# Folding the last residual into TensorE's sum, sharing the last norms and casts, and another path for the first norm factors

### What is the reference?

```python
x = L0_attn_z                                    # (1, 2048, 128) float32
x = x + 0.5 * ffn(layernorm(x), w_gate, w_up, w_down)
x = x + attention(layernorm(x), ...)             # 16 heads of 64, softmax over 2048 keys
x = x + 0.5 * ffn(layernorm(x), w_gate, w_up, w_down)

def layernorm(x):  return (x - mean(x)) / sqrt(var(x) + 1e-5)
def ffn(x, ...):   h = silu(x @ (w_gate/127).T) * (x @ (w_up/127).T); return h @ (w_down/127).T
```

### What does the change do?

- The two tiles of the residual are multiplied with the identity into the banks of the last attention product, ahead of the transposes of that product, and the product is accumulated on top. The statistics read the banks; VectorE copies the sums to `X` afterwards.
- The second of the last two tiles is centred by VectorE and scaled by ScalarE, the first stays with VectorE. Of the two casts of the transposed tiles ScalarE keeps one and VectorE takes one. The high and low passes of the last hidden chunks are interleaved.
- The first block's norm factor is a root on ScalarE and a reciprocal on VectorE, in place of a power on GpSimd, and the first block is normed by VectorE in place of ScalarE.
- `fkT` and `fvT` are cleared by VectorE in place of GpSimd, with a semaphore of their own.
- The filling matmuls are fewer, and the four lists have another order.

```diff
-WARMING = 28
-WARM_STEP = 7
-WARM_END = 13
-WARM_LAST = 3
+WARMING = 16
+WARM_STEP = 6
+WARM_END = 8
+WARM_LAST = 1
...
 SCALAR_BEFORE = each(
-    "norm0 0", "cast 0", "T0 0", "cast 1", "H0 0", "cast 2", "T0 1", "cast 3", "H0 1", "H0 2", "norm0 2", "H0 3",
+    "sq 0", "T0 0", "cast 0", "cast 1", "H0 0", "cast 2", "cast 3", "T0 1", "H0 1", "H0 2", "norm0 2", "H0 3", "H0 4",
...
 VECTOR_BEFORE = each(
-    "ln0 0", "ln0 1", "ln0 2", "T0 0", "norm0 1", "ln0 3", "H0 0", "T0 1", "H0 1", "H0 2", "wvT 0", "H0 3", "H0 4",
+    "ln0 0", "rs 0", "norm0 0", "ln0 1", "T0 0", "ln0 2", "norm0 1", "H0 0", "ln0 3", "T0 1", "H0 1", "H0 2", "wvT 0",
...
 POOL_BEFORE = each(
-    "ln0 0", "ln0 1", "bk 0", "ln0 2", "ln0 3", "bv_fo 0", "HP0 3", "HP0 4", "HP0 5", "ln1 0", "HP0 6", "ranges 0",
+    "ln0 1", "bk 0", "ln0 2", "ln0 3", "bv_fo 0", "HP0 3", "HP0 4", "HP0 5", "ln1 0", "HP0 6", "ranges 0", "HP0 7",
...
-            fill(nc.gpsimd.memset(fkT[:, :, :], 0.0), 7)
-            fill(nc.gpsimd.memset(fvT[:, :, :, :], 0.0), 8)
...
+                elif what == "sq":
+
+                    act.wait_ge(cleared, 1)
+                    act.wait_ge(stats_ready, 1)
+                    nc.scalar.activation(deviation[:, :], meanvar[:, 0:TPB, 1], ACT.Sqrt, bias=eps[:, 0:1]
+                                         ).then_inc(deviation_ready, 1)
+                    nc.scalar.activation(warm[:, 1:2], ident[:, 0:1], ACT.Silu)
...
-            nc.scalar.activation(warm[:, :], ident[:, 0:1], ACT.Silu)
+            nc.scalar.activation(warm[:, 0:1], ident[:, 0:1], ACT.Sqrt)
...
-            for u in range(OWN_TILES):
-                act.wait_ge(tile_turned, u + 1)
-                nc.scalar.copy(XT[:, P * u:P * (u + 1)], tile_banks[u][:, 0:P]).then_inc(tile_hi, 1)
+            act.wait_ge(last_centred, 1)
+            act.wait_ge(factors_ready, len(FACTORS))
+            nc.scalar.activation(XN[:, 1, :], XC[:, :], ACT.Copy, scale=rstd[:, 1:2]).then_inc(last_normed[1], 1)
+            act.wait_ge(tile_turned, 1)
+            nc.scalar.copy(XT[:, 0:P], tile_banks[0][:, 0:P]).then_inc(tile_hi[0], 1)
...
+                elif what == "rs":
+
+                    dve.wait_ge(deviation_ready, 1)
+                    link(nc.vector.reciprocal(rstd[:, 0:TPB], deviation[:, :]))
...
+            nc.vector.memset(eps[:, :], EPS).then_inc(cleared, 1)
+            nc.vector.memset(fkT[:, :, :], 0.0).then_inc(cleared, 1)
+            nc.vector.memset(fvT[:, :, :, :], 0.0).then_inc(cleared, 1)
...
             for u in range(OWN_TILES):
                 dve.wait_ge(last_out, u + 1)
-                nc.vector.tensor_tensor(X[:, u, :], sum_banks[u][:, 0:EMBED], X[:, u, :], ALU.add
-                                        ).then_inc(last_added, 1)
-            for u in range(OWN_TILES):
-                dve.wait_ge(last_added, u + 1)
-                last = nc.vector.bn_stats(stats[:, u, :], X[:, u, :])
+                last = nc.vector.bn_stats(stats[:, u, :], sum_banks[u][:, 0:EMBED])
             link(last)
             for u in range(OWN_TILES):
                 last = nc.vector.bn_aggr(meanvar[:, u, :], stats[:, u, :])
             last.then_inc(stats_ready, 1)
+            dve.wait_ge(stats_ready, len(NORMS))
+            nc.vector.tensor_scalar(XC[:, :], sum_banks[1][:, 0:EMBED], meanvar[:, 1, 0:1], None, ALU.subtract
+                                    ).then_inc(last_centred, 1)
+            for u in range(OWN_TILES):
+                nc.vector.tensor_copy(X[:, u, :], sum_banks[u][:, 0:EMBED]).then_inc(last_added, 1)
+            dve.wait_ge(last_added, OWN_TILES)
             dve.wait_ge(factors_ready, len(FACTORS))
-            for u in range(OWN_TILES):
-                nc.vector.tensor_scalar(XN[:, u, :], X[:, u, :], meanvar[:, u, 0:1], rstd[:, u:u + 1],
-                                        ALU.subtract, ALU.mult).then_inc(last_normed, 1)
+            nc.vector.tensor_scalar(XN[:, 0, :], X[:, 0, :], meanvar[:, 0, 0:1], rstd[:, 0:1],
+                                    ALU.subtract, ALU.mult).then_inc(last_normed[0], 1)
+            dve.wait_ge(tile_turned, OWN_TILES)
+            nc.vector.tensor_copy(XT[:, P:2 * P], tile_banks[1][:, 0:P]).then_inc(tile_hi[1], 1)
...
+            for u in range(OWN_TILES):
+                nc.tensor.matmul(sum_banks[u][:, 0:EMBED], ident[:, :], X[:, u, :], start=True, stop=False)
             pe.wait_ge(u_normalised, BLOCKS)
...
                 nc.tensor.matmul(sum_banks[u][:, 0:EMBED], every(UT, u), GG[:, EMBED * (BLOCKS - 1):EMBED * BLOCKS],
-                                 start=True, stop=True).then_inc(last_out, 1)
+                                 start=False, stop=True).then_inc(last_out, 1)
...
+            high_passes(0)
+            high_passes(1)
+            pe.wait_ge(tile_lo, OWN_TILES)
+            low_passes(0)
+            high_passes(2)
+            low_passes(1)
+            low_passes(2)
```

More of the change, by code:

```diff
@@ L93 @@
 TENSOR_BEFORE = each(
[L94 to L98, removed]
@@ L99 @@
-    *maxima(0, 12, 13), "qp 5", *maxima(0, 13, 15), "V 2", *maxima(0, 15, 16), "G 0", *maxima(1, 0, 1), "G 1",
-    *maxima(1, 1, 2), "nm 0", "qp 6", *maxima(1, 2, 4), "scores 0", *maxima(1, 4, 8), "scores 1")
-SCALAR_BEFORE = each(
[5 rows of a table removed]
-VECTOR_BEFORE = each(
-    "ln0 0", "ln0 1", "ln0 2", "T0 0", "norm0 1", "ln0 3", "H0 0", "T0 1", "H0 1", "H0 2", "wvT 0", "H0 3", "H0 4",
[L109 to L112, removed]
+    "T0 0", "warm 0", "H0 0", "H0 1", "T0 1", "H0 2", "H0 3", "H0 4", "T0 2", "MH 0", "wvS 0", "H0 5", "D0 0", "H0 6",
@@ new lines @@
+    "H0 7", "T0 3", "ranges 0", "H0 8", "MH 1", "D0 1", "H0 9", "H0 10", "T1 0", "scales 0", "MH 2", "H0 11", "TQ 0",
+    "D0 2", "qp 0", "K 0", "D0 3", "T1 1", *maxima(0, 0, 2), "qp 3", *maxima(0, 2, 3), "K 1", *maxima(0, 3, 4), "V 0",
+    "bout 0", "c 0", *maxima(0, 4, 5), "T1 2", *maxima(0, 5, 7), "qp 1", *maxima(0, 7, 8), "K 2", "V 1", "T1 3",
+    "qp 4", *maxima(0, 8, 10), "K 3", *maxima(0, 10, 12), "qp 2", "V 3", "qp 7", *maxima(0, 12, 14), "qp 5",
+    *maxima(0, 14, 15), "V 2", *maxima(0, 15, 16), "G 0", *maxima(1, 0, 2), "G 1", "qp 6", "nm 0", *maxima(1, 2, 4),
@@ L113 @@
+    "scores 0", *maxima(1, 4, 8), "scores 1")
+SCALAR_BEFORE = each(
[5 rows of a table added]
+VECTOR_BEFORE = each(
[3 rows of a table added]
+    *maxima(0, 0, 1), "ln1 3", *maxima(0, 1, 3), "K 1", *maxima(0, 3, 5), "norm1 3", "c 0", *maxima(0, 5, 7), "K 2",
+    *maxima(0, 7, 11), "K 3", *maxima(0, 11, 16), "shift 0", *maxima(1, 0, 2), "nm 0", *maxima(1, 2, 8))
 POOL_BEFORE = each(
[3 rows of a table removed]
[3 rows of a table added]
 AFTER = each("ln2 0")
 NO_BANK = ("values", "X1", "norm0", "norm1", "ln0", "ln1", "ln2", "H0", "HP0", "bv_fo", "scores", "warm",
-           "xb", "shift", "tallest")
+           "xb", "shift", "sq", "rs", "tallest")
@@ L253, in build @@
         OUT = sb("OUT", [P, OWN_TILES, EMBED])
+        XC = sb("XC", [P, EMBED])
         stats = sb("stats", [P, TILES, 6])
@@ L261, in build @@
         ones = sb("ones", [P, P])
-        warm = sb("warm", [P, 1])
+        warm = sb("warm", [P, 2])
         minus_half = sb("minus_half", [P, TPB])
+        eps = sb("eps", [P, 1])
+        deviation = sb("deviation", [P, TPB])
         w_t = sb("w_t", [P, 2, HIDDEN], F16)
@@ L356, in build @@
         const_ready = sem("const_ready")
+        cleared, deviation_ready = sem("cleared"), sem("deviation_ready")
         dve_chain, pool_chain = sem("dve_chain"), sem("pool_chain")
@@ L385, in build @@
             sem("last_turned"), sem("last_copied"), sem("last_out"), sem("last_added"))
-        last_normed, tile_turned, tile_hi, tile_lo = sem("last_normed"), sem("tile_turned"), sem("tile_hi"), sem("tile_lo")
+        last_centred, last_normed = sem("last_centred"), [sem(f"last_normed{u}") for u in range(OWN_TILES)]
+        tile_turned, tile_lo = sem("tile_turned"), sem("tile_lo")
+        tile_hi = [sem(f"tile_hi{u}") for u in range(OWN_TILES)]
         last_gate, last_up, last_silu, last_hidden = (
@@ L467, in _ @@
             sp.dma_start(fqT[:, :, :], fcq).then_inc(fc_in["fqT"], 16)
-            sp.wait_ge(const_ready, 7)
+            sp.wait_ge(cleared, 2)
             for a in range(2):
@@ L472, in _ @@
             sp.dma_start(bo_row[:, :], fco_b.rearrange("(o d) -> o d", o=1)).then_inc(fc_in["fo"], 16)
-            sp.wait_ge(const_ready, 8)
+            sp.wait_ge(cleared, 3)
             for a in range(2):
@@ L769, in _ @@
                 if (what, i) == ("H0", NTB * HC - 1):
-                    nc.scalar.activation(warm[:, :], ident[:, 0:1], ACT.Exp)
+                    nc.scalar.activation(warm[:, 0:1], ident[:, 0:1], ACT.Exp)
             for t in range(EARLY, STEPS):
                 probabilities(t)
-            nc.scalar.activation(warm[:, :], ident[:, 0:1], ACT.Silu)
+            nc.scalar.activation(warm[:, 0:1], ident[:, 0:1], ACT.Silu)
             act.wait_ge(last_turned, 1)
```

(38 more changed lines are left out.)

### Where does the old version spend its time?

One profiled execution on the slowest core, in us unless ns is written; L12 is line 12 of the kernel. 1 busy time (PEld: TensorE's weight loads), 2 busy tenths in 40 slices (PEclk: granted clock), 3 DMA queues, 4 the chain that ended last, 5 costly groups with the idle time before them and its releaser, 6 DMA issues.

```text
span 205.0 us, 6008 instructions; the slowest of 8 cores (204.1 to 205.0 us)
## 1 busy us (share of the span) xinstructions
PE 195.8 (96%) x2397; PEld 133.8 (65%) x2397; DVE 155.1 (76%) x343; ACT 173.6 (85%) x239; POOL 160.4 (78%) x140
## 2 busy tenths in 40 slices
PE   7999999999989999999999999999999989999793
PEld 7975775755633566666666666666666657777692
DVE  2379985899999966866876786696686678889643
ACT  2359999599879999999989989989999997997611
POOL 7669889958979999999999999999999994000010
PEclk9999999999999999999999999999999999999999
DMA  5991000111100000000000000000000000000000
GB/s 139 250 200 18 3 2 5 26 26 41 45 19 0 5 3 0 3 4 0 5 0 3 0 4 3 0 3 0 3 2 5 3 0 4 3 0 5 3 0 26
DMA packets 11357, 4.41 MB, mean 22 GB/s; under 512 B 6849, under 2 KB 11074, under 8 KB 11330
## 3 DMA queue, kind: packets, MB, share of 16 engines
q1 hardware_dynamic: 10770, 3.51, 8.3%
q10 hardware_dynamic: 560, 0.52, 1.1%
HBM read 3.10 MB, written 0.13 MB: 16 GB/s over the span
## 4 chain that ended last, share of the span: by engine, by line
PE 78%; DVE 15%; issue 3%; ACT 3%; POOL 0%; DVEq 0%; POOLq 0%
PE banks L1252 12%; PE banks L1253 12%; PE banks L1092 12%; PE banks L1319 7%; PE banks L1323 7%; PE banks L1321 6%; PE banks L1331 6%; DVE pm L874 5%; PE banks L1139 4%; PE banks L1085 4%; PE banks L1074 2%; DVE Pl L986 1%; ACT work L762 1%; DVE KK L870 1%; ACT Ph L752 1%
## 5 line engine op out<-in xcount | busy, mean ns | idle before, releaser
L559 POOL TENSOR_TENSOR Pl<-work,Ph 128x1024 f16<-128x1024 f32 x52 | 108.7, 2127 | 0.9 <-ACT work L762 0.9
L874 DVE TENSOR_REDUCE pm<-banks 128x1 f32<-128x512 f32 x128 | 86.6, 689 | 25.9 <-PE banks L1092 25.3
L762 ACT ACTIVATE work<-banks,scales 128x1024 f32<-128x1024 f32 x63 | 69.7, 1112 | 1.3 <-PE banks L1253 1.3
L752 ACT ACTIVATE Ph<-banks,scales 128x1024 f16<-128x1024 f32 x59 | 65.9, 1117 | 5.4 <-PE banks L1253 5.2
L1319 PE MATMUL banks<-TT,Ph 128*128 128x65 f16 x512 | 57.7, 192 | 0.8 <-DVE fo_u L997 0.6
L1323 PE MATMUL banks<-TT,Pl 128*128 128x65 f16 x512 | 57.8, 194 | 0.0
L1321 PE MATMUL banks<-TT,Ph 128*128 128x64 f16 x512 | 57.6, 191 | 0.0
L1321 PEld LDWEIGHTS banks<-TT,Ph 128*128 128x128 f16 x512 | 47.2, 97 | 12.0
L1319 PEld LDWEIGHTS banks<-TT,Ph 128*128 128x128 f16 x512 | 48.1, 98 | 7.7 <-DVE fo_u L997 1.2
L1252 PE MATMUL banks<-QQ,KK 128*128 128x512 f16 x128 | 48.4, 378 | 0.9 <-ACT work L762 0.5
L1253 PE MATMUL banks<-QL,K 66*128 66x512 f16 x128 | 48.6, 380 | 0.0
(11 more groups left out here) (157 smaller groups left out, 254.8 us busy)
## 6 DMA issues: line engine op xcount, KB each, us to landing
X<-in_z SPq DMA_DIRECT2D x3, 256.0 KB, 7.0
fo_u<-in_fco SPq DMA_DIRECT2D x1, 512.0 KB
QQ<-QQ SPq DMA_DIRECT2D x16, 32.0 KB, 1.9
QL<-shift_parts SPq DMA_DIRECT2D x28, 0.5 KB, 2.0
fqT<-in_fcq SPq DMA_DIRECT2D x1, 260.0 KB, 4.7
fkT<-in_fck SPq DMA_DIRECT2D x2, 128.0 KB, 4.5
fvT<-in_fcv SPq DMA_DIRECT2D x2, 128.0 KB, 6.1
K<-KK SPq DMA_DIRECT2D x4, 64.0 KB, 2.0
```

The costliest lines, as they stand in the source:

```text
L559: nc.gpsimd.tensor_tensor(Pl[:, t % RING, :], Pf[:, t % FULL_RING, :], Ph[:, t % RING, :], ALU.subtract).then_inc(lo_ready, 1)
L752: nc.scalar.activation(Ph[:, t % RING, :].rearrange("p (k q) -> p k q", k=KPS), scores, ACT.Exp, scale=scales[:, 2:3])
L762: nc.scalar.activation(Pf[:, t % FULL_RING, :].rearrange("p (k q) -> p k q", k=KPS), scores, ACT.Exp, scale=scales[:, 2:3]).then_inc(exp_d ...
L874: return nc.vector.reduce_max(pm[:, block_ % 2, tile, chunk:chunk + 1], full, AXX)
```

### What were the times without the change?

| | us |
|---|---|
| median of 3 runs | 207.32 (206.9 to 207.33) |
| the profiled execution's own time | 207.05 |
| its span on the slowest core (core 0) | 205.0 |
| spans of all cores | 204.1 to 205.0 |
| PE busy / ACT / POOL / DVE | 195.8 / 173.6 / 160.4 / 155.1 |

### What happened to the run time?

The kernel needs nearly the same time, 0.36% less.

| | before | after |
|---|---|---|
| device time, median of 14 executions | 207.10 us (206.90 to 207.35) | 206.34 us (205.98 to 207.14) |
| ratio to before, 95% interval | | 0.9964 (0.9956 to 0.9972) |
| the profiled execution's own time / its longest span | 207.05 / 205.0 us | 206.75 / 204.6 us |

The change takes 0.76 us off where 1.9 us were forecast. Two stretches have changed, and each is measured from an event that is common to both kernels. "Landing" is the moment at which VectorE begins the statistics of the second block, which is when that block has arrived.

The account below looks back on a forecast made before the run. The start was bounded by filling matmuls holding TensorE, then VectorE's list until about 16 us; the end by its chain of adds, norms and filling. 207.3 - 0.9 (start) - 1.0 (end) = 205.4 us, range 204.3 to 206.6 us.

Parts of the forecast that it names:

- the filling at the start holds everything back: Start: 56 filling matmuls hold TensorE until 10.84 us, delaying the first transposes; 32 would end at about 7 to 8 us.
- VectorE's 1.29 us of idle time go: Start: VectorE idles 1.29 us before the first remainder; with the cast ready earlier, this idle time disappears.
- 0.9 us of this reach the end: Start: some of the 1.29 us is lost to new waits; 0.9 us carries through because TensorE is nearly full afterwards.
- 1.0 us come from the end: Last 10 us: dropped adds, side-by-side norms, shared casts and interleaved low passes together save 1.0 us.
- the dropped adds: End: adds leave the path, so the statistics start about 0.4 us sooner.
- the side-by-side norms: End: two norms, 0.60 us one behind the other, run side by side and save some 0.2 us more.
- the casts and interleaved passes: End: shared casts and interleaved low passes let the first hidden chunk start some 0.4 us sooner.
- the clock might fall with less filling: Between 7 and 13 us: idle TensorE's clock falls, first blocks' hidden products run at half speed, 208.3 us; slower: chance 0.05.

### Why was the prediction right in its direction and too large in its size?

The time fell inside the stated range (204.3 to 206.6 us), with faster as the likely side. The forecast point was 205.4 us and the measured median is 206.34 us: the gain was 0.76 us in place of 1.9 us. Both of its terms were too large: the start was put at 0.9 us and gave about 0.3 us, the end was put at 1.0 us and gave about 0.7 us. Times at the start are counted here from the landing of the second block of tokens, the moment at which VectorE begins its statistics.

- **That the filling at the start holds everything back, and that VectorE's 1.29 us of idle time go: right for the core that was read, not for all.** The first filling ends at 6.85 to 8.04 us in place of 9.57 to 10.84 us, the idle time is gone on every core, and the second block's remainder comes 5.76 us behind the landing of its data in place of 6.33 us (medians of the cores). But the 1.29 us were core 0's, with the latest end of the filling. The other cores had stood idle for 1.02 us or less, and on three of them no idle time shows. From landing to the first attention scores core 0 gains 1.10 us (49.78 to 48.68 us) and core 3, where the block had landed latest, loses 0.2 us (48.48 to 48.68 us). The slowest core counts, and after the change that is one on which the block lands late, so one core's idle time was not a measure of the gain.
- **That 0.9 us of this reach the end: wrong, and here the largest part was lost.** The forecast held that TensorE is nearly full from there on and would carry the gain. It read VectorE's list behind the landing as a list of fixed durations. One of them is no duration: the scaling of the 64x128 `wvT` tile is held until the GpSimd instruction in progress ends. In the kernel before it took 0.89 us on core 0, ending 0.07 us behind a GpSimd product of 1.90 us. After the change VectorE came to it 0.66 us sooner behind the landing (8.89 to 8.23 us, medians of the cores), and GpSimd came to its product only 0.17 us sooner (7.99 to 7.82 us), so the scaling took 1.56 us and ended 9.79 us behind the landing, at 9.78 us before.
- **This is the main cause of the gain that didn't come.** With GpSimd's product written as two instructions of half the width and nothing else changed, the scaling took 0.70 us and the kernel 205.84 us (ratio to before 0.9937, where the change has 0.9964), with the scores 0.50 us sooner behind the landing. With the scaling done by ScalarE they came 0.51 us sooner and the kernel took 205.57 us. Without the hold the start gives 0.78 us from landing to scores (48.96 to 48.18 us, medians of the cores); with it, 0.28 us. That 0.78 us are near the forecast 0.9 us is partly luck, as the forecast came from the idle time of one core. Nor is a gain carried on in full: of 0.85 us won by VectorE where the hold was shortened, 0.50 us reached the scores. The rows for it were in the profile before: 0.89 us for 128 elements a partition, where four instructions with 128 elements each took 1.11 us together. The Trainium skill, SBUF — State Buffer, section "SBUF: two separate sides", states that VectorE in a mode with two ports and GpSimd shut each other out from a shared pair of ports for a whole instruction, whichever started first. The traces agree for the case in which GpSimd is first, with the scaling's end 0.07 to 0.09 us behind that of GpSimd's instruction.
- **That 1.0 us come from the end: right in kind, 0.7 us in size.** With the end's part of the change alone the kernel took 206.52 us, 0.6 us less than before by the ratio of 0.9970, and the traces put the shortening at 0.68 us. This is the main cause of the gain that came. Term by term: the dropped adds were forecast at 0.4 us and gave 0.38 us; the side-by-side norms were forecast at 0.2 us and gave nothing; the casts and interleaved passes were forecast at 0.4 us, and the stretch from the first hidden pass to the down product became 0.31 us shorter, with nothing gained ahead of it. No run takes these terms apart; they are read from the two traces. The norms gave nothing because ScalarE's started 0.37 us behind its factor, so that the pair ended 0.66 us behind VectorE's start, where both in a row on VectorE had taken 0.60 us. With one unrelated activation added ahead, ScalarE's started 0.10 us behind the factor and the end took 8.66 us in place of 8.86 us. So the forecast 0.2 us were there and were lost to ScalarE's late start.
- **That the clock might fall with less filling and make the kernel slower, 208.3 us: right that it falls, wrong in size.** It did on one to three cores in 4 of the 14 executions (mean clock 0.992 in place of 1.000), which took 206.74 to 207.14 us where the other ten took 205.98 to 206.58 us: 0.6 us, in some executions. The median of those ten is 206.2 us, so by estimate the clock takes 0.14 us of the median gain. With the gap filled by 16 more matmuls no core fell in five executions, and the median was 206.51 us, no better than the changed kernel's; that filling itself held back the hidden matmuls on two cores of the profiled execution.

How much the start gives by itself is left with a wide interval: with the start's part alone the kernel took 206.87 us, 0.15 to 0.5 us less than before.

### What carries over to other kernels?

A duration in a profile may be a wait. Compare an instruction with others of its size before you sum it into a list, and look at what the other engine that reads the same memory is doing when it ends; if the ends coincide on every core, it will follow that other engine and not your change. Where a small VectorE instruction must run in the shadow of a long GpSimd one, split the long one, or give the small one to ScalarE. When a stretch is shortened on one engine only, ask which engines still come to it at the old time: GpSimd's product here moved 0.17 us where VectorE's scaling moved 0.66 us. And before you price an idle time, read it on every core: here it was 1.29 us on the slowest core and none showed on three others.

### What did the runs show that was not expected?

- One VectorE instruction took from 0.28 us to 1.93 us with the same operands, set by when one GpSimd instruction ended. Two one-column VectorE instructions passed beside the same GpSimd product in 0.15 and 0.16 us, and a reduction over 1024 elements took 1.20 us beside GpSimd's next instructions as in every kernel: what holds is not any VectorE instruction.
- ScalarE's last norm started 0.37 us or 0.10 us behind the factor that it waits for, within 0.02 us the same on all cores of one kernel, by whether one more instruction stood ahead of it in its stream. The cause is open.
- TensorE's idle time of 2.10 us ahead of 10.86 us on core 2 was followed by the lower clock on that core, and one of 1.90 us ahead of 10.94 us on core 7 in the same execution was not.
